# Two chunks transposed for the router ahead of the attention blocks, a third chunk's projections among them, and a new order of SyncE's program

### Which function is being tuned?

```python
xn  = layernorm(x)                                  # x: 4 x 1024 x 128, float32
q, k, v = lowrank(xn, ...)                          # 8 heads of 16
attn = softmax(q @ k.T / 4) @ v                     # for each of 4 batches and 8 heads
z   = layernorm(xn) * ln_w + ln_b                   # the second normalisation
logits = z @ router_w                               # 8 experts
top_idx, top_score = argmax(logits), sigmoid(max(logits))
routed = expert_mlp[top_idx](z * top_score)         # silu(x @ gate) * (x @ up) @ down
shared = silu(z @ sh_gate) * (z @ sh_up) @ sh_down
out = x + attn + xn + routed + shared
```

### What does the change do?

- The z jobs of chunks 0 and 1 go ahead of the blocks, each with its logits behind it; the other six stand at every fourth slot from -47 to -27, with their logits two slots behind. ScalarE normalises chunks 1 to 3 ahead of its loop.
- TensorE's filler matmuls: 32 calls ahead of the blocks become 13, 5, 9 and 3, around the z jobs, and the doubled blocks of the lead (same matmuls again, into a bank that nobody reads) only run from block 24 on.
- The x, q, k, v jobs of chunk 2 move from slots 5 to 15 into the lead (-18 to -10), those of chunk 3 from 25 to 33 to -4 to 5; those of chunk 4 but v from 71 to 75 to 17 to 21, of chunk 5 but v from 91 to 107 to 107 to 115, of chunk 7 but v from 221 to 237 to 235 to 243. The shared MLP of chunk 0 starts at 30 instead of 17. GpSimd's normalisations and residuals move with them.
- SyncE sends the turned maxima one slot earlier, ahead of everything else of its slot; the stores of a chunk's parts that would fall on places 16 to 26 of a half group's 32 slots go to place 27.
- All but one of the first loads of heads are issued by SyncE; ScalarE issues one instead of four.
- VectorE, not GpSimd, adds the last attention output.

```diff
--- before.py
+++ after.py
@@ -60,13 +60,16 @@
         return n
 
     for i in range(NHALF_G):
-        place(BPH * i - 10, "nm", i)
+        place(BPH * i - (10 if i else 12), "nm", i)
     for j in range(NHALF_G - 1):
         place(BPH * (j + 1) + 4, "out", j)
     place(NGAP, "out", NHALF_G - 1)
-    for c in range(NCH):
-        place(4 * c - LEAD + 2, "z", c)
-    LOGITS = AT["z", NCH - 1] + 3
+
+    place(-LEAD - 6, "z", 0)
+    place(-LEAD - 3, "z", 1)
+    for c in range(2, NCH):
+        place(4 * (c - 2) - LEAD + 1, "z", c)
+    LOGITS = AT["z", NCH - 1] + 2
     ROUTE = 3
     RANK = place(ROUTE + 7, "rank", 0) + 1
     TILE0, TILE_STEP = 84, 8.2
@@ -74,14 +77,15 @@
         n = place(TILE0 + int(k * TILE_STEP), "tile", k)
         if k < NS:
             place(n + 2, "gu", k)
-    for b, n in zip(range(1, B), (4, 66, 190)):
-        for c in (G * b, G * b + 1):
-            n = place(n, "x", c)
-            n = place(max(n + 2, AT["k", c - 1] + 15 if c % 2 else 0), "q", c)
+    for b, starts in zip(range(1, B), ((-18, -6), (16, 106), (190, 228))):
+        n = starts[0]
+        for c, start in zip((G * b, G * b + 1), starts):
+            n = place(max(n, start), "x", c)
+            n = place(max(n + 2, AT["k", c - 1] + 15 if c % 2 else n + 2), "q", c)
             n = place(n + 2, "k", c) + 10
         for c in (G * b, G * b + 1):
             place(4 * NU // B * (b - 1) + 3 if b > 1 else AT["k", c] + 2, "v", c)
-    for c, n in zip(range(NCH), (8, 30, 54, 150, 200, 300, 440, 460)):
+    for c, n in zip(range(NCH), (30, 44, 58, 150, 200, 300, 440, 460)):
         for i in range(IC):
             n = place(n, "gate", c * IC + i) + 3
             n = place(n, "up", c * IC + i) + 2
@@ -92,14 +96,20 @@
 
         return n - n % BPH + 8 if 8 < n % BPH < 18 else n
 
-
+    def quiet(n):
+
+        return n - n % BPH + 27 if 16 <= n % BPH <= 26 else n
+
+
+    XN_AT_3 = 18 - LEAD + BPH // 2
     LOW_AT = {AT["k", c] + 6: c for c in range(2, NCH)}
-    PARTS_AT = {AT["k", c] + 11: c for c in range(2, NCH)}
-    XN_AT = {calm(AT["x", c] - 8) if c > 3 else 4 * c - 20: c for c in range(2, NCH)}
-    RES_AT = {calm(AT["k", c] + 9) if c > 3 else 4 * c + 38: c for c in range(2, NCH)}
+    PARTS_AT = {quiet(AT["k", c] + 11): c for c in range(2, NCH)}
+    ROWS_OUT = {c: n for n, c in PARTS_AT.items()}
+    XN_AT = {calm(AT["x", c] - 8) if c > 3 else (2 - LEAD, XN_AT_3)[c - 2]: c for c in range(2, NCH)}
+    RES_AT = {calm(AT["k", c] + 9) if c > 3 else (-LEAD, -LEAD + BPH, 2, 12)[c]: c for c in range(NCH)}
     PIECE_AT = {}
     for g in range(2, NGRP):
-        first = max(AT["k", g // G * 2 + 1] + 18 + 24 * (g % G), 4 * UPG * (g - 2) + 2)
+        first = max(ROWS_OUT[g // G * 2 + 1] + 7 + 24 * (g % G), 4 * UPG * (g - 2) + 2)
         assert first + 24 <= 4 * UPG * g - LEAD, (g, first)
         for piece in range(2 * NSLOT):
             PIECE_AT[first + 2 * piece] = (g, piece)
@@ -245,8 +255,6 @@
         N_F, N_W, N_W2, N_R = 6, 3, 3, 3
         N_GROUP = 2 * NSLOT
 
-        Z_JOB = {AT["z", c]: c for c in range(NCH)}
-
         def store_rows(queue, first, n):
             queue.dma_start(out_t[:, first:first + n, :], RES[:, first:first + n, :]).then_inc(out_stored, 16)
 
@@ -338,8 +346,10 @@
                     sp.wait_ge(low_done, 2 * c + k + 1)
                     store_first(sp, c, k, 2)
             sp.wait_ge(pre_out, 16 * N_PRE)
-            for h in range(HG):
+            load_head(sp, 0, 1)
+            for h in range(1, HG):
                 load_head(sp, h, 1)
+                load_head(sp, h, 0)
             for c in range(2):
                 for k in range(2):
                     store_parts(c, k, rest_out)
@@ -378,7 +388,7 @@
                              down_w[ds(experts.pop(k), 1), :, :].rearrange("e (c p) d -> p (e c) d", p=P)).then_inc(wd_in[k % 2], 16)
 
             for n in range(-LEAD, NGAP + 1):
-                kind, k = job(n - 2)
+                kind, k = job(n - 1)
                 if kind == "nm":
                     sp.wait_ge(misc_read, IX["nm", k] + 1)
                     b, g, qh = half_of(k)
@@ -390,6 +400,7 @@
                         for piece in range(N_GROUP):
                             load_piece(sp, 1, piece)
                         zero_slots()
+                kind, k = job(n - 2)
                 if kind == "gu":
                     if k + 3 < NS:
                         sp.wait_ge(xe_done, k + 2)
@@ -521,6 +532,8 @@
                 nc.gpsimd.tensor_tensor(HR[:, k % 2, :], GUR[:, 0:I], THR[:, :], ALU.add).then_inc(hr_done, 1)
 
             def add_output(j):
+                if j == NHALF_G - 1:
+                    return
                 b, g, qh = half_of(j)
                 t = slice(b * TB + qh * TC, b * TB + (qh + 1) * TC)
                 c = 2 * b + qh
@@ -555,13 +568,16 @@
                         last = nc.gpsimd.tensor_scalar(ZALL[:, c * TC + j, 0:D], RES[:, c * TC + j, :], MV[:, c, j, 0:1],
                                                        RSTD[:, c, 1, j:j + 1], ALU.subtract, ALU.mult)
                     last.then_inc(z_late, 1)
-            nc.gpsimd.memset(ZER[:, :], 0.0)
-            nc.gpsimd.iota(PREF[:, :, :], pattern=[[0, NT], [-1, E]], base=E, channel_multiplier=0,
-                           allow_small_or_imprecise_dtypes=True)
-            nc.gpsimd.iota(T128[:, :, :], pattern=[[0, E], [P, NT]], base=0, channel_multiplier=0,
-                           allow_small_or_imprecise_dtypes=True)
-            nc.gpsimd.iota(TIDX[:, :, :], pattern=[[1, NS], [0, E]], base=0, channel_multiplier=0,
-                           allow_small_or_imprecise_dtypes=True).then_inc(route_consts, 1)
+
+            def count_up():
+                nc.gpsimd.memset(ZER[:, :], 0.0)
+                nc.gpsimd.iota(PREF[:, :, :], pattern=[[0, NT], [-1, E]], base=E, channel_multiplier=0,
+                               allow_small_or_imprecise_dtypes=True)
+                nc.gpsimd.iota(T128[:, :, :], pattern=[[0, E], [P, NT]], base=0, channel_multiplier=0,
+                               allow_small_or_imprecise_dtypes=True)
+                nc.gpsimd.iota(TIDX[:, :, :], pattern=[[1, NS], [0, E]], base=0, channel_multiplier=0,
+                               allow_small_or_imprecise_dtypes=True).then_inc(route_consts, 1)
+
             for n in range(-LEAD, NGAP + 3):
                 done, first = divmod(n + LEAD, BPH)
                 if first == 0 and 1 <= done <= NHALF_G:
@@ -577,18 +593,19 @@
                     scale_rows(k + 2)
                 if job(n - 1)[0] == "gu":
                     hidden(job(n - 1)[1])
-                if n in (2 - LEAD, 4 - LEAD):
-                    residual((n + LEAD) // 2 - 1)
+                if n in RES_AT:
+                    residual(RES_AT[n])
                 if n in XN_AT:
                     c = XN_AT[n]
                     if c >= 4:
                         pool.wait_ge(misc_ps, IX["x", c - 2] + 1)
                     else:
                         pool.wait_ge(xnT_ps, c - 1)
+                        pool.wait_ge(res_done, c - 1)
                     o.done(root(c, 0))
                     normalize(c, lambda j: XN[:, c % 2, j, :]).then_inc(xn_done, 1)
-                if n in RES_AT:
-                    residual(RES_AT[n])
+                if n == XN_AT_3 + 1:
+                    count_up()
                 if kind == "k":
                     split_chunk(k)
                 if n - 2 in LOW_AT:
@@ -670,11 +687,6 @@
             for c in range(2):
                 act.wait_ge(v_ps, c + 1)
                 place_values(c, c).then_inc(v_ev, 1)
-            act.wait_ge(pre_out, 16 * N_PRE)
-            for h in range(HG):
-                load_head(act, h, 0)
-            normalize_twice(1)
-            normalize_twice(2)
 
             def o_evacuate(j):
                 act.wait_ge(pv_done, (j + 1) * TB)
@@ -738,6 +750,13 @@
                 act.wait_ge(crest_done, c - 1)
                 nc.scalar.activation(PARTS0[:, :, 1, :], QF0[:, :, :], ACT.Copy).then_inc(cmid_done, 1)
 
+            read_job("z", 0)
+            act.wait_ge(pre_out, 16 * N_PRE)
+            load_head(act, 0, 0)
+            normalize_twice(1)
+            read_job("z", 1)
+            normalize_twice(2)
+            normalize_twice(3)
             for n in range(-LEAD, NGAP + 1):
                 v, gap = divmod(n, 4)
                 if n == 0:
@@ -750,8 +769,8 @@
                     if v < NU and gap % 2 == 0:
                         exp(v + 1, gap // 2)
                 read_job(*job(n))
-                if n + 8 in Z_JOB and 3 <= Z_JOB[n + 8] < Z_LATE:
-                    normalize_twice(Z_JOB[n + 8])
+                if n == AT["z", 2]:
+                    normalize_twice(4)
                 if n == ROUTE + 2:
                     act.wait_ge(mxl_done, 1)
                     nc.scalar.activation(SCO[:, :], MXL[:, :], ACT.Tanh, scale=0.5).then_inc(tanh_done, 1)
@@ -963,6 +982,12 @@
```

(33 more changed lines are left out.)

### What did one profiled run look like?

The page is one execution under the profiler, slowest core; times in us unless marked ns, Lnnn a source line. Parts: engine busy times, 40 slices in busy tenths (PEclk is TensorE's granted clock), DMA queues, the critical chain, the costliest instruction groups (busy, mean ns, idle before and its releaser), DMA issues.

```text
span 578.7 us, 23401 instructions
## 1 busy us (share of the span) xinstructions
PE 532.5 (92%) x10088; PEld 306.5 (53%) x10088; DVE 398.5 (69%) x700; ACT 375.6 (65%) x553; POOL 341.1 (59%) x506
## 2 busy tenths in 40 slices
PE   7799898999959989999999989999999999999993
PEld 2455343544434556656656556656656666554441
DVE  7776998687644757777756667676767777897500
ACT  2551475665555757777678777775766777775783
POOL 6392522888894765544779675544454654288650
PEclk8999999999987989999999999999999999999998
DMA  6650342324133234322344234322342221111141
GB/s 166 161 149 2 120 171 84 120 67 130 49 121 88 75 112 126 117 75 58 108 135 130 58 114 128 114 71 63 95 124 81 76 72 31 26 35 47 29 140 36
DMA packets 63466, 53.59 MB, mean 93 GB/s; under 512 B 9283, under 2 KB 55427, under 8 KB 63363
## 3 DMA queue, kind: packets, MB, share of 16 engines
q1 hardware_dynamic: 58595, 46.80, 27.8%
q0 software_dynamic: 2048, 4.21, 2.5%
q10 hardware_dynamic: 2720, 1.08, 0.8%
HBM read 35.38 MB, written 16.42 MB: 90 GB/s over the span
## 4 chain that ended last, share of the span: by engine, by line
PE 66%; DVE 12%; issue 7%; POOL 4%; ACT 4%; DMA 3%; SPq 3%; POOLq 0%; DVEq 0%; ACTq 0%
PE PS L989 49%; PE PS L1148 12%; DVE MXP L838 4%; DVE MXP L835 3%; DMA QS<-NMT 2%; PE PS L1120 2%; SPq L386 2%; DVE HID L948 1%; ACT U L691 1%; POOL XN L470 1%; PE PS L1062 1%; ACT PARTS L708 1%; DVE HID L943 1%; PE PS L1080 1%; PE PS L995 1%
## 5 line engine op out<-in xcount | busy, mean ns | idle before, releaser
L838 DVE TENSOR_REDUCE MXP<-PS 128x1 f32<-128x512 f32 x464 | 309.5, 689 | 131.9 <-PE PS L989 129.7
L691 ACT ACTIVATE U<-PS 128x1024 f32<-128x1024 f32 x256 | 257.3, 1027 | 69.6 <-PE PS L989 66.1
L989 PE MATMUL PS<-KS,QS 96*32 96x512 bf16 x2204 | 217.1, 384 | 11.7 <-DVE MXP L838 5.7
L989 PE MATMUL PS<-QS,KS 99*32 99x512 bf16 x2048 | 159.7, 382 | 14.3 <-DMA QS<-NMT 11.6
L1148 PE MATMUL PS<-U,VST 128*32 128x256 f32 x2048 | 158.3, 382 | 0.6 <-ACT U L691 0.6
L989 PEld LDWEIGHTS PS<-KS,QS 96*32 96x32 bf16 x2204 | 63.5, 95 | 86.7 <-DVE MXP L838 42.4
L989 PEld LDWEIGHTS PS<-QS,KS 99*32 99x32 bf16 x2048 | 59.5, 97 | 62.2 <-DMA QS<-NMT 15.2
L1148 PEld LDWEIGHTS PS<-U,VST 128*32 128x32 f32 x2048 | 69.4, 112 | 43.1 <-issue 6.4
L519 POOL TENSOR_TENSOR GUR<-GUR 128x256 f32<-128x256 f32 x39 | 28.6, 734 | 38.9 <-ACT GUR L729 38.4
L989 PE MATMUL PS<-U,WGU 128*32 128x128 f32 x1248 | 42.4, 274 | 0.0
L610 POOL DMA_INDIRECT ZALL<-slot_y,DSTI x32 | 30.6, 957 | 18.5 <-DMA slot_y<-U 10.1
(11 more groups left out here) (137 smaller groups left out, 576.4 us busy)
## 6 DMA issues: line engine op xcount, KB each, us to landing
QS<-split_scr SPq DMA_DIRECT2D x42, 128.0 KB, 2.9
KS<-split_scr SPq DMA_DIRECT2D x42, 128.0 KB, 2.9
WGU<-in_gate_w_dram SPq DMA_DIRECT2D x39, 128.0 KB, 2.2
WGU<-in_up_w_dram SPq DMA_DIRECT2D x39, 128.0 KB, 2.4
WD<-in_down_w_dram SPq DMA_DIRECT2D x39, 128.0 KB, 2.5
split_scr<-PARTS SPq DMA_DIRECT2D x12, 384.0 KB, 3.1
U<-slot_x SPq DMA_DIRECT2D x39, 64.5 KB, 2.5
slot_y<-U SPq DMA_DIRECT2D x39, 64.0 KB, 1.6
```

What stands on the lines that cost most here:

```text
L691: nc.scalar.activation(PR[:, (v % 2) * 2 + hp], PS[:, 2 * hp:2 * hp + 2, :], ACT.Exp, scale=SCALE).then_inc(p_done, 1)
L838: nc.vector.tensor_reduce(MXP[:, i % 2, j // 2, j % 2:j % 2 + 1], PS[:, block_bank(m), :], AX.X, ALU.max).then_inc(a_max, 1)
L989: last = mm(dst[cols], lhsT[:, cols], rhs, **flags)
```

### How long did it take before?

| what | before |
|---|---|
| time, median of 3 | 579.77 us |
| the profiled execution: its own time / its span | 580.41 us / 578.7 us |
| TensorE matmul (PE) busy | 532.5 us, 92% of the span |
| VectorE (DVE) busy | 398.5 us, 69% |
| ScalarE (ACT) busy | 375.6 us, 65% |
| GpSimd (POOL) busy | 341.1 us, 59% |
| shares of the chain that ended last | PE 66%, DVE 12%, issue 7%, POOL 4%, ACT 4%, DMA 3%, SPq 3% |
| of the DMA share, the sending of the turned maxima (QS<-NMT) | 2% |
| granted TensorE clock, mean of the span | 0.98 of full speed |

### Faster or slower?

The edit cost 1.8% of the run time.

The changed kernel takes 590.72 us (median; 589.82 to 591.92), the kernel before 580.05 us beside it: a ratio of 1.0184, with a 95% interval of 1.0161 to 1.0207. It is slower by 1.8%. The profiled execution took 589.82 us, its span is 587.8 us against 578.7 us.

The account below looks back on a forecast made before the run. It took TensorE to set the time in the lead while z jobs run. Gains of 6 (lead), 7 (hole), 2 (sending the maxima elsewhere) and 1 (chunk 2's projections), less 3 (chunk 5), made 13 us: 567 us, between 561 and 574.

Parts of the forecast that it names:

- six periods of about 2.76 us are 16.6 us: In the lead: six four-block periods with a z job, each about 2.76 us once the doubled blocks are dropped, 16.6 us together.
- strongest way to slower: In the z periods: without doubled blocks the granted clock falls, TensorE work doubles (16.6 us more), about 583 us; slower: chance 0.05.
- The other twelve pairs cost 13.7 us: In the lead, beside the six z periods: twelve pairs of blocks at 1.14 us each, 13.7 us.
- forecast gain of 6 us in the lead: Lead about 30 us instead of 38, less 2 for a later first block and waits on ScalarE's normalisations: about 6 us.
- Chunk 2's projections leave the full slots, about 1 us: In the full slots behind the lead: chunk 2's projections moving out was to save about 1 us.
- I expect 7 us back: Hole from 160 to 180 us: turned maxima no longer behind a store, chunk 4 off the scatter; 7 us gained.
- new hole at chunk 5 among the expert tiles: At chunk 5's new place among the expert tiles: a smaller hole may open, counted as 3 us lost.
- The last add on VectorE: At the last attention output: the add on VectorE was to save a few tenths of a us.

### Why was the prediction wrong?

The measured outcome, 590.72 us and 1.8% slower, has two causes; each was shown by taking it back alone. Dropping the doubled blocks of the lead halved TensorE's granted clock there: with them put back alone the kernel took 580.07 us, and the ratio to the kernel before fell from 1.0184 to 0.9982. And the store of chunk 2's parts, which came ahead with the chunk, stood right behind the zeroing of the expert slots in SyncE's program, where in the kernel before it was issued 18 us later: with the zeroing issued behind that store, and nothing else changed, the kernel took 582.66 us, a ratio of 1.0014. With both it took 573.2 us, 0.9864.

- **The step that failed: "six periods of about 2.76 us are 16.6 us".** A period is four blocks of the lead with one z job (a chunk's transposes and logits for the router). The forecast took the matmul durations of the old lead, measured at a clock of 1.00, and subtracted the doubled blocks as if they were only load. They were what kept the clock up. Without them the clock read 0.50 from 40 to 60 us and the period was 4.80 us; with them back, and all else as changed, it was 3.31 us. The same line alone in the kernel before made the period 5.12 us, where it was 3.51, and cost 2.1%. The forecast had named this as its strongest way to slower (583 us) and left it within a chance of 0.05; the one fall of the clock that it had read stood beside a hole in TensorE's work. Here the clock fell right behind a gap of 0.95 us, but then stayed low with 10.00 us busy in 10, so a busy row did not tell whether the work would keep the clock. The Trainium skill, "TensorE: Matmul & The Clock Gate", section "HAM oscillation — how this bites in real kernels", tells of idle gaps in the work as what lowers the clock. This case's trace agrees only in part: a gap stood ahead of the fall, but no row shows one in the 20 us in which the clock stayed at 0.50. With the doubled blocks that gap was 0.36 us, so no run tells whether it began the fall, and what it was in the doubled blocks that held the clock (float32 transposes and logits of 8 columns stand around them) is left open.
- **"The other twelve pairs cost 13.7 us": too small.** This is the second half of the lead, in which the forecast charged chunk 2's jobs nothing. With both losses taken back, and the clock held, it took 17.05 us: chunk 2's jobs add TensorE work there, about 1.1 us for each of q, k and v, and waits for ScalarE of 0.73 and 0.74 us. The first exponential, which ends the lead, came at 68.76 to 69.60 us with the doubled blocks put back, and at 65.04 us before. An estimate of the lead as it was forecast, without the doubled blocks and with the clock held, takes 6 x (3.31 - 2.76) = 3.3 us off and still ends at 65.5 us or later. So the forecast gain of 6 us in the lead was not to be had.
- **"Chunk 2's projections leave the full slots, about 1 us": not so.** With both losses taken back, slots 0 to 32 took 43.53 us and 37.01 before, 6.5 us more. By the dictionary of slots they hold six of the chunks' jobs (x, q, k, v) instead of seven, since chunk 4's moved in as chunk 2's moved out; and the granted clock read 0.66 from 70 to 75 and from 90 to 95 us, where it was 1.00 before. No run separates what costs the 6.5 us.
- **"I expect 7 us back" from the old hole: right in kind, too small.** This is the stretch of slots 64 to 96, in which TensorE waited 5.70 us for the turned maxima. It took 31.37 instead of 44.90 us, 13.5 us less; TensorE's longest wait for the turned maxima fell from 5.7 to 0.9 us, all such waits from 11.6 to 2.3 us. How much of it SyncE's order gave, and how much the chunks' new places, was not separated.
- **The hole that was not foreseen.** The forecast looked for a new hole at chunk 5 among the expert tiles and counted 3 us for it. None shows there: slots 96 to 128 took 31.96 instead of 34.84 us. The hole came at chunk 3: ScalarE may write its parts only when chunk 2's are stored, and that store waited behind 2.5 MB of zeroing. TensorE idled 7.56 us, and its clock read 0.50 for the 5 us behind that (92 to 97 us). The call that zeroes the slots stands in the diff, unchanged, in SyncE's program beside the first maxima; the forecast followed chunk 2 on GpSimd and ScalarE and not into SyncE's queue. Whether the store waited for its turn in that queue or for a share of the bandwidth is open.
- **The last add on VectorE: right, and small.** It takes 0.42 us there, and the store behind it is issued 585.14 - 582.52 = 2.62 us after the last evacuation starts, where it was 573.13 - 570.08 = 3.05 us.

The last add in the timeline after:

```profile
584.68 0.42 DVE L989 TENSOR_TENSOR RES<-RES,U 128x256 f32<-128x256 f32 x1
...
585.14 0.47 ACTq L259 DMA_DIRECT2D out_dram<-RES  x1
```

### What carries over to other kernels?

Filler matmuls that write where nobody reads need not be time to be won (here, taking them out alone cost 2.1%): take them out alone first, and read the granted clock of the stretch, before any sum counts on their going. When a job moves to another stretch, charge its work and its waits there. When a job moves earlier, follow each of its transfers to its new neighbours in the queue that issues it: a store that a buffer waits for belongs ahead of bulk that nobody waits for yet. A gain at one hole (13.5 us here) can be real and still be covered by two losses elsewhere; landmarks that both traces share, stretch by stretch, show it at once.

### What did the runs show of the hardware that was not expected?

In the changed kernel the granted clock stayed at its lower level while TensorE's records show no idle time: 0.50 from 40 to 60 us with 10.00 us busy in each 10. It rose again in the stretch from 60 to 66 us (0.75), after the lead had come, at 56.45 us, to its last 24 blocks, most of which run doubled and none of which has a z job. More matmuls made the same stretch shorter: with the doubled blocks put back, a period of the lead took 3.31 us for 28 block matmuls, against 4.80 us for 16, with the same logits and transposes.
